# Affine output in the PSUM bank of its transposes, the fold's splits on one engine and in two halves, two score tiles on either side of a down tile

## The chip, the core and the metric

One NeuronCore of a Trainium2 chip. The metric is the device time in microseconds of one execution of the whole program. The engines work side by side and wait for each other through semaphores: TensorE (PE, multiplies matrices and transposes, writes into PSUM), VectorE (DVE), ScalarE (ACT), GpSimd (POOL, cannot reach PSUM) and SyncE (SP, issues the transfers). PSUM has eight banks; the kernel uses them as two rings of four, `ring` and `acc`.

## The reference

A macaron block on x of shape [2, 512, 256] in float32: half a feed-forward network, attention, half the same feed-forward network, each with a residual.

```python
x = x + 0.5 * ffn(layernorm(x))      # ffn: hidden = fwht(silu(x @ W1.T) * (x @ W3.T)); out = hidden @ W2.T
x = x + attn(layernorm(x))
x = x + 0.5 * ffn(layernorm(x))
# attn, with h = layernorm(x) * ln_gamma + ln_beta, fused = h @ expand.T (query, key, linear, pre_gelu):
geglu = linear * gelu(pre_gelu)                        # 512 columns: 256 local, 256 value
scores = query @ key.T / sqrt(32) + softplus(pos_mult) * (k - q), causal
out = concat(geglu_local, softmax(scores) @ value) @ project.T
return x + out
```

W1 and W3 have 1024 rows; fwht is a Walsh-Hadamard transform of length 1024.

## The kernel before, in words

Each of the two batches (b) is four tiles of 128 tokens (i). Every float32 operand of a product is held as a high part and a low part: ScalarE copies the value into a rounded type (high), VectorE subtracts that from the value (low), and TensorE adds three products. Every tile thus passes TensorE, ScalarE, VectorE, and only then is it an operand.

`steps()` writes out one order of tiles, STEPS, and TensorE, ScalarE and VectorE each walk through that list; an instruction that waits holds everything behind it on its engine. The kinds: `t` transposes a normalized tile into the lower half of an `acc` bank; `up` makes two 128x512 products (two `ring` banks) which are gated into a chunk of the hidden layer; `had` multiplies 512 columns of the mixed second weight by the Hadamard matrix; `down` multiplies the hidden layer by W2; `qk`, `loc`, `val` are the attention's projections; `score`, `pt` (probabilities transposed), `av`, `open`, `out` the rest. A bank of `acc` is reused by the tile four places later, once the tile in it is released.

**The fold.** The transform is applied to W2 once, not to the hidden layer. POOL does two stages of butterflies on 1024-column rows, VectorE the third (`last_mixing`, L695, four pieces of 512 columns), each piece is split into high (`split_w2s` on ScalarE, L545) and low (pieces 0 and 1 on VectorE, L701; pieces 2 and 3 on POOL in halves, L509). All four high copies stand behind step up(0,1,0), that is feed-forward 0, batch 1, chunk 0. A `had` step multiplies one piece on TensorE; ScalarE copies the result (L653) and VectorE subtracts (L924), which gives two of the eight chunks of W2 that down(0,0,0) needs. The second half of the gating of an `up` chunk (ScalarE's copy L571 and VectorE's subtraction L805) is held back by one step where the next step is of a kind in `deferred`; in front of a `had` step it is done first. The transfer of the attention's weights waits for the last low piece, since it lands in the same memory.

**The affine step.** For attention's `t` tiles, x * gamma + beta goes from PSUM into one of two SBUF buffers `hfull`: even tiles by ScalarE (L605), odd ones by VectorE (L818), two instructions of 128 columns. The high copy (L614) and low subtraction (L832) read that buffer. From the third tile on, the affine step waits until the low part of the tile two before is done. `hfull` also holds the zeros that TensorE multiplies at the start (`warm`).

**The scores.** Batch 0's `score` tiles 0 to 3 (128, 256, 384, 512 columns) stand between down(0,1,2) and down(0,1,3). VectorE negates, biases and takes the row's least (L854); ScalarE's four exponentials (L590) stand behind score tile 3, VectorE's reciprocal and scaling (L862, L864) likewise. After down(0,1,3), VectorE adds the tile to the residual (L872, L874) and takes batch 1's statistics (L727 to L736); POOL takes the root (L455); VectorE's normalizing (L745) of batch 1 stands behind its gate (L799) of loc(0,0,0), and this gate behind ScalarE's Gelu (L564), whose table is loaded behind the exponentials. The transposes t(1,1,0) to t(1,1,3) follow the two `loc` tiles on TensorE, then val(0,0,0) to val(0,0,3) and pt(0,0,0) to pt(0,0,2). POOL meanwhile adds the outer norm to the residual (`add_outer`, L464, L468).

Of the kernel before, what the change touches and what calls it, by code (L numbers as in the profile page):

```python
# [31 lines left out]
P = 128  # L32
B, S, D, H = 2, 512, 256, 1024
QK, EXP = D // 8, 2 * D
NT = S // P
# [34 lines left out]
def steps():  # L70

    def first_ffn():
        up, t = [tiles("up", 0, b, NC) for b in range(B)], [tiles("t", n, 1 - n) for n in range(B)]
        had = tiles("had", 0, 0)
        return (tiles("t", 0, 0) + up[0][:6] + t[0][:2] + up[0][6:7] + t[0][2:] + up[0][7:] + up[1][:EARLY - 1]
                + had[:2] + up[1][EARLY - 1:EARLY] + had[2:] + tiles("down", 0, 0) + up[1][EARLY:5] + t[1][:2]
                + up[1][5:6] + t[1][2:] + up[1][6:])  # L90

    def attention():

        down, t = tiles("down", 0, 1), tiles("t", 1, 1)
        loc, val, score, pt, av = ([tiles(kind, 0, b, n) for b in range(B)] for kind, n in
                                   (("loc", KD), ("val", NT), ("score", NT), ("pt", NT), ("av", KD)))
        return ([("qk", 0, 0, 0)] + down[:3] + score[0] + down[3:]
                + loc[0] + t + val[0] + pt[0][:3] + [("qk", 0, 1, 0)] + pt[0][3:]
                + loc[1][:1] + av[0][:1] + loc[1][1:] + score[1] + av[0][1:] + val[1][:2] + pt[1] + val[1][2:])

    def outputs():

        head, tail, t = tiles("open", 0, 1), tiles("out", 0, 1), tiles("t", 2, 0)
        return (alternate(tiles("open", 0, 0), tiles("out", 0, 0)) + tiles("av", 0, 1, KD)
                + head[:2] + t[:1] + tail[:1] + t[1:2] + tail[1:2] + head[2:3] + t[2:3] + tail[2:3] + t[3:]
                + head[3:] + tail[3:])

    def second_ffn():
        up = [tiles("up", 1, b, NC) for b in range(B)]
        return (up[0][:4] + alternate(tiles("t", 2, 1), up[0][4:]) + up[1][:1] + tiles("down", 1, 0)  # L110
                + up[1][1:] + tiles("down", 1, 1))

    return first_ffn() + attention() + outputs() + second_ffn()


STEPS = steps()

W2S_SPLITS_AFTER = {("up", 0, 1, 0): (0, 1, 2, 3)}
DVE_W2S_SPLITS = 2
ATT_SPLITS_AFTER = {("down", 0, 0, 1): (0,), ("down", 0, 0, 2): (1, 2), ("down", 0, 0, 3): (3,),  # L120
                    ("up", 0, 1, 3): (4,), ("up", 0, 1, 5): (5,), ("up", 0, 1, 6): (6,)}

# [3 lines left out]
def deferred(following):  # L126


    return following[0] in ("up", "loc", "val", "t")


def numbered(kinds):
# [80 lines left out]
def build_macaron(nc, x_d, w13_d, w2_d, expand_d, proj_d, const_d, gb_d, pos_d, out_d):  # L213
    with ExitStack() as ctx:
# [25 lines left out]
        gated = sb("gated", [P, GATE_BUFS, S])  # L240
        outer = sb("outer_norm", [P, 2, D])
        normed = sb("normed", [P, NT, D])
        hfull = sb("affine_T", [P, 2, D])
        bias = sb("position_bias", [P, S])
        const = sb("const", [P, 2 * P + 2])
        ident, had = const[:, 0:P], const[:, P:2 * P]
        qmask, kmask = const[:, 2 * P:2 * P + 1], const[:, 2 * P + 1:2 * P + 2]
        HADR = sb("hadamard", [P, P], F32R)
        gb = sb("gamma_beta", [P, 2 * KD])
        warm = hfull[:, 0].bitcast(mybir.dt.bfloat16)  # L250
        NS = len(STATS)
        bn = sb("bn", [P, NS * NT, 6])
        mv = sb("mean_var", [P, NS * NT, 2])
# [18 lines left out]
        ident_set, ident_ready = sem("ident_set"), sem("ident_ready")  # L272
        w13_hi, w13_lo, pool_w13_lo = sem("w13_hi"), sem("w13_lo"), sem("pool_w13_lo")
        w2_mixed, w2_last_mixed = sem("w2_mixed"), sem("w2_last_mixed")
        w2s_hi, w2s_split, pool_w2s_split = sem("w2s_hi"), sem("w2s_split"), sem("pool_w2s_split")
        w2_hi, w2_lo, had_ready = sem("w2_hi"), sem("w2_lo"), sem("had_ready")
        att_hi, att_split = sem("att_hi"), sem("att_split")
        act_ready, gate_ready, gate_hi, gate_lo = sem("act_ready"), sem("gate_ready"), sem("gate_hi"), sem("gate_lo")
# [28 lines left out]

        def w2s_piece(n):

            return (w2s_split, n + 1) if n < DVE_W2S_SPLITS else (pool_w2s_split, 2 * (n - DVE_W2S_SPLITS + 1))  # L310

        def product_tile(s):

# [11 lines left out]

        def acc_bank(s):
            return acc[:, ACC_PLACES[s] % 4]

        def filled(s):

# [98 lines left out]
        @block.gpsimd  # L429
        def _(pool):  # L430
            nc.gpsimd.memset(minus_half[:], -0.5).then_inc(half_ready, 1)
            nc.gpsimd.memset(hfull[:, 0], 0.0).then_inc(warm_ready, 1)
            nc.gpsimd.memset(ident, 1.0).then_inc(ident_set, 1)
            pool.wait_ge(ident_set, 1)
            nc.gpsimd.affine_select(out=ident, in_=ident, compare_op=ALU.is_equal, fill=0.0, base=0,
# [66 lines left out]
            pool.wait_ge(w2_mixed, NC)  # L502
            for c in (0, 1, 4, 5):
                butterfly(1, c)
            for n in range(DVE_W2S_SPLITS, NC * D // SPLIT):
                pool.wait_ge(w2s_hi, n + 1)
                for half in range(2):
                    r = slice(n * SPLIT + half * D, n * SPLIT + (half + 1) * D)
                    nc.gpsimd.tensor_tensor(w2s[:, 1, r], w2_raw[:, 1, r], w2s[:, 0, r].bitcast(F32),  # L509
                                            ALU.subtract).then_inc(pool_w2s_split, 1)  # L510

            pool.wait_ge(rel_ready, 1)
            pool.wait_ge(pos_slope, 3)
            nc.gpsimd.tensor_scalar(bias[:], bias[:], pos[:, 5:6], None, ALU.mult).then_inc(rel_ready, 1)
# [12 lines left out]
        def _(act):  # L527
# [65 lines left out]
            def transposed_high(s):  # L593
                _, f, b, i = s
                xt_free(act, s)
                if f == 1:
                    a = NT * b + i
                    if a % 2 == 0:

                        act.wait_ge(*filled(s))  # L600
                        if a >= 2:
                            act.wait_ge(xt_lo, NORMED[s] - 1)
                        for k in range(KD):
                            c = slice(k * P, (k + 1) * P)
                            nc.scalar.activation(hfull[:, 0, c], acc_bank(s)[:, c], ACT.Identity, scale=gb[:, k:k + 1],  # L605
                                                 bias=gb[:, KD + k:KD + k + 1]).then_inc(affine_even, 1)
                        act.wait_ge(affine_even, KD * (a // 2 + 1))
                    else:
                        act.wait_ge(affine_odd, KD * (a // 2 + 1))
                    src = hfull[:, a % 2]  # L610
                else:
                    act.wait_ge(*filled(s))
                    src = acc_bank(s)[:, 0:D]
                nc.scalar.activation(XT[:, b, 0, :, i * P:(i + 1) * P], src.rearrange("p (k m) -> p k m", k=KD),  # L614
                                     ACT.Copy).then_inc(xt_hi, 1)
# [7 lines left out]
            for s in STEPS:  # L623
# [6 lines left out]
                if kind == "t":  # L630
                    if s == ("t", 1, 0, 0):
                        act.wait_ge(gb_in, 16)
                    transposed_high(s)
                    if s == ("t", 0, 0, 1):
                        split_w13(1)
                    if s == ("t", 0, 0, NT - 1):
                        split_w13(2)
                        split_w13(3)
                if pending:
                    gate_high(pending)  # L640
                pending = s if kind in ("up", "loc", "val") else None
# [6 lines left out]
                    split_w2s(n)  # L648
                for n in ATT_SPLITS_AFTER.get(s, ()):
                    split_att(n)  # L650
                if kind == "had":
                    act.wait_ge(*filled(s))
                    nc.scalar.activation(W2[:, 2 * i:2 * i + 2, 0, :],  # L653
                                         acc_bank(s).rearrange("p (c d) -> p c d", d=D), ACT.Copy).then_inc(w2_hi, 1)
                if kind == "qk":
                    act.wait_ge(*filled(s))
                    if b:
# [26 lines left out]
        def _(dve):  # L684
# [123 lines left out]
            def affine(s):  # L808

                a = NT * s[2] + s[3]  # L810
                dve.wait_ge(*filled(s))
                if a == 1:
                    dve.wait_ge(gb_in, 16)
                else:
                    dve.wait_ge(xt_lo, NORMED[s] - 1)
                for k in range(KD):
                    c = slice(k * P, (k + 1) * P)
                    nc.vector.tensor_scalar(hfull[:, 1, c], acc_bank(s)[:, c], gb[:, k:k + 1],  # L818
                                            gb[:, KD + k:KD + k + 1], ALU.mult, ALU.add).then_inc(affine_odd, 1)
                dve.wait_ge(affine_odd, KD * (a // 2 + 1))  # L820

            def transposed_low(s):
                _, f, b, i = s
                n = NORMED[s]
                if f == 1:
                    a = NT * b + i
                    source = hfull[:, a % 2]
                else:
                    source = acc_bank(s)[:, 0:D]
                dve.wait_ge(xt_hi, n + 1)  # L830
# [54 lines left out]
            for n, s in enumerate(STEPS):  # L885
# [6 lines left out]
                if kind == "t":  # L892
# [10 lines left out]
                        split_w13(1)  # L903
                    if s == ("t", 0, 0, NT - 1):
                        split_w13(2)
                if pending:
                    gate_low(pending)
                pending = s if kind in ("up", "loc", "val") else None
# [3 lines left out]
                    ffn_normalize(0, 1)  # L912
                if s == ("up", 0, 0, NC - 1):
                    dve.wait_ge(w2_mixed, 2 * NC)
                    for m in range(NC * D // SPLIT):
                        last_mixing(m)
                if s == ("up", 0, 1, 0):
                    for m in range(DVE_W2S_SPLITS):
                        split_w2s(m)
                if s == ("had", 0, 0, 3):  # L920
                    position_magnitude()
                if kind == "had":
                    dve.wait_ge(w2_hi, i + 1)
                    nc.vector.tensor_tensor(W2[:, 2 * i:2 * i + 2, 1, :],  # L924
                                            acc_bank(s).rearrange("p (c d) -> p c d", d=D),
                                            W2[:, 2 * i:2 * i + 2, 0, :].bitcast(F32), ALU.subtract).then_inc(w2_lo, 1)
                for m in ATT_SPLITS_AFTER.get(s, ()):
                    split_att(m)
                if kind in ("down", "out"):
# [237 lines left out]
```

## Time and profile before

| | us |
|---|---|
| three runs | 205.29, 205.68, 205.74 (median 205.68) |
| profiled execution | 205.63, of which the span from the first to the last instruction is 203.9 |
| busy: TensorE / VectorE / ScalarE / GpSimd | 195.3 / 135.3 / 96.8 / 54.1 |

Start times below are counted from the first instruction. A row of the timeline gives start, length from first to last, engine, source line, operation, result and operands, count, and in brackets the idle time of the engine ahead of it and what ended that. Instructions of one engine overlap a little: what counts for a chain is the distance from start to start. A matmul's modelled end lies after the start of the next.

### The profile page before, as it was taken

The numbers are of one execution on the slowest core, as the hardware profiler recorded it, in microseconds if no ns is written. First come the engines' busy times: TensorE is split into PE (matmuls) and PEld (weight loads), VectorE is DVE, ScalarE is ACT, GpSimd is POOL, SyncE is SP. The second block draws the span as 40 slices with busy tenths as digits, with TensorE's granted clock in tenths as the row PEclk, the third lists the DMA queues.
The fourth block names the chain that finished last, engine by engine and source line by source line (L and its number), as shares of the span: only waits on it lengthen the run. The fifth ranks groups of instructions, "written<-read, shape, count | busy, mean of one in ns | idle before, by whom it ended". The sixth has DMA issues, their size and how long they took to land.

```text
span 203.9 us, 2885 instructions
## 1 busy us (share of the span) xinstructions
PE 195.3 (96%) x981; PEld 160.6 (79%) x981; DVE 135.3 (66%) x323; ACT 96.8 (47%) x193; POOL 54.1 (27%) x61
## 2 busy tenths in 40 slices
PE   7899999799999998999899999999999999999994
PEld 2598888578888887888688889688888888888883
DVE  3759678985699854989668788784864522355521
ACT  2476465569039561757758912234563301433200
POOL 3279694900659700089200002010000000000000
PEclk9999999999999999999999999999999999999999
DMA  5990000071000020000200000000000011000011
GB/s 171 361 303 5 0 2 0 2 298 39 0 0 0 3 51 0 0 6 0 51 0 0 5 0 0 0 2 3 0 0 0 0 55 51 0 0 0 3 51 51
DMA packets 4798, 7.72 MB, mean 38 GB/s; under 512 B 816, under 2 KB 3248, under 8 KB 4528
## 3 DMA queue, kind: packets, MB, share of 16 engines
q1 hardware_dynamic: 4352, 7.15, 10.7%
q10 hardware_dynamic: 432, 0.39, 0.6%
q8 instruction: 8, 0.13, 0.3%
q14 instruction: 6, 0.05, 0.1%
HBM read 5.97 MB, written 1.05 MB: 34 GB/s over the span
## 4 chain that ended last, share of the span: by engine, by line
PE 72%; DVE 15%; POOL 6%; DMA 2%; issue 2%; ACT 1%; SPq 0%; DVEq 0%
PE ring L971 43%; PE acc L971 26%; POOL w_raw L487 2%; DMA w_raw<-w_in 2%; POOL w_raw L485 2%; DVE normed L745 2%; PE acc L1004 1%; DVE bn L727 1%; DVE hidden_T L805 1%; DVE normed_T L832 1%; DVE residual L872 1%; DVE gated L799 1%; DVE w_raw L695 1%; DVE residual L874 1%; DVE w_prod_split L701 1%
## 5 line engine op out<-in xcount | busy, mean ns | idle before, releaser
L971 PE MATMUL ring<-normed_T,w_split 128*128 128x512 f32 (+1 forms) x408 | 91.0, 380 | 0.4 <-DVE normed_T L832 0.4
L971 PEld LDWEIGHTS ring<-normed_T,w_split 128*128 128x128 f32 x408 | 72.5, 188 | 14.7 <-DVE normed_T L832 0.9
L564 ACT ACTIVATE gated<-ring 128x512 f32<-128x512 f32 (+1 forms) x44 | 24.2, 558 | 49.8 <-PE ring L971 48.5
L971 PE MATMUL acc<-w_split,hidden_T 128*128 128x512 f32 (+1 forms) x256 | 46.4, 341 | 0.5 <-DVE w_split L924 0.5
L971 PEld LDWEIGHTS acc<-w_split,hidden_T 128*128 128x128 f32 x256 | 39.5, 189 | 7.0 <-DVE w_split L924 1.0
L799 DVE TENSOR_TENSOR gated<-gated,ring 128x512 f32<-128x512 f32 (+1 forms) x38 | 23.6, 628 | 25.1 <-PE ring L971 23.9
L872 DVE TENSOR_TENSOR residual<-residual,acc 128x256 f32<-128x256 f32 x24 | 10.1, 419 | 22.4 <-PE acc L971 22.3
L805 DVE TENSOR_TENSOR hidden_T<-gated,hidden_T 128x512 fp32r<-128x512 f32 x30 | 21.5, 716 | 3.9 <-ACT hidden_T L571 3.5
L571 ACT ACTIVATE hidden_T<-gated 128x512 fp32r<-128x512 f32 x30 | 18.8, 627 | 10.6 <-DVE gated L799 10.0
L448 POOL TENSOR_TENSOR rstd<-var_eps,minus_half 128x4 f32<-128x4 f32 x5 | 5.4, 1076 | 37.2 <-DVE var_eps L736 37.1
L971 PE MATMUL acc<-proj_split,hidden_T 128*128 128x512 f32 x64 | 13.1, 348 | 0.3 <-DVE hidden_T L941 0.2
L971 PE MATMUL ring<-expand_split,normed_T 128*128 128x512 f32 x48 | 11.7, 396 | 0.0
L971 PE MATMUL ring<-normed_T,expand_split 128*128 128x512 f32 x48 | 11.6, 394 | 0.0
L614 ACT ACTIVATE normed_T<-acc 128x256 fp32r<-128x256 f32 x16 | 5.9, 380 | 11.8 <-PE acc L1004 11.8
L971 PEld LDWEIGHTS acc<-proj_split,hidden_T 128*128 128x128 f32 x64 | 9.8, 189 | 2.2 <-DVE hidden_T L941 0.5
L464 POOL TENSOR_SCALAR outer_norm<-residual,mean_var,rstd 128x256 f32<-128x256 f32 x8 | 11.2, 1406 | 0.2
L727 DVE BATCH_NORM_STATS2 bn<-residual 128x6 f32<-128x256 f32 x24 | 8.5, 413 | 3.6 <-DMA residual<-x_in 3.4
L874 DVE TENSOR_TENSOR residual<-residual,acc 128x256 f32<-128x256 f32 x24 | 10.1, 421 | 0.8
L971 PEld LDWEIGHTS ring<-normed_T,expand_split 128*128 128x128 f32 x48 | 8.8, 188 | 1.7
L971 PEld LDWEIGHTS ring<-expand_split,normed_T 128*128 128x128 f32 x48 | 8.8, 188 | 1.7
L1004 PE MATMUL acc<-const,normed 128*128 128x128 f32 x48 | 7.8, 274 | 0.7 <-DVE normed L745 0.5
L1004 PEld LDWEIGHTS acc<-const,normed 128*128 128x128 f32 x48 | 5.9, 140 | 3.2 <-issue 1.4
(86 smaller groups left out, 203.9 us busy)
## 6 DMA issues: line engine op xcount, KB each, us to landing
w_raw<-w_in SPq DMA_DIRECT2D x7, 256.0 KB, 4.6
w_raw<-expand_in SPq DMA_DIRECT2D x1, 1152.0 KB, 5.2
w_raw<-w_in SPq DMA_DIRECT2D x1, 1024.0 KB, 6.9
out<-residual SPq DMA_DIRECT2D x8, 128.0 KB, 1.7
residual<-x_in SPq DMA_DIRECT2D x6, 128.0 KB, 6.3
w_raw<-proj_in SPq DMA_DIRECT2D x1, 512.0 KB, 6.1
normed<-normed SPq DMA_DIRECT2D x4, 128.0 KB, 2.2
residual<-x_in ACTq DMA_DIRECT2D x2, 128.0 KB, 2.9
```

The source lines that it names most:

```text
L448: nc.gpsimd.tensor_tensor(rstd[:, c], ve[:, c], minus_half[:], ALU.pow).then_inc(rstd_ready, 1)
L464: nc.gpsimd.tensor_scalar(outer[:, t % 2], X[:, b, t], mv[:, c, 0:1], rstd[:, c:c + 1], ALU.subtract, ALU.mult).then_inc(outer_ready, 1)
L564: nc.scalar.activation(gated[:, n % GATE_BUFS, 0:w], ring_bank(s)[:, 0:w], ACT.Silu if s[0] == "up" else ACT.Gelu).then_inc(act_ready, 1)
L571: nc.scalar.activation(gate_dst(s, 0), product_tile(s), ACT.Copy).then_inc(gate_hi, 1)
L614: nc.scalar.activation(XT[:, b, 0, :, i * P:(i + 1) * P], src.rearrange("p (k m) -> p k m", k=KD), ACT.Copy).then_inc(xt_hi, 1)
L727: nc.vector.bn_stats(bn[:, first + m], X[:, b, t]).then_inc(bn_done, 1)
L799: nc.vector.tensor_tensor(product_tile(s), gated[:, n % GATE_BUFS, 0:w], linear, ALU.mult)\
L805: nc.vector.tensor_tensor(gate_dst(s, 1), product_tile(s), gate_dst(s, 0).bitcast(F32), ALU.subtract)\
L872: nc.vector.tensor_tensor(X[:, b, t], X[:, b, t], acc_bank(s)[:, D:2 * D], ALU.add).then_inc(x_half, 1)
L874: nc.vector.tensor_tensor(X[:, b, t], X[:, b, t], acc_bank(s)[:, 0:D], ALU.add).then_inc(x_done, 1)
L971: return nc.tensor.matmul(out, stationary, moving, start=start, stop=stop)
L1004: ins = nc.tensor.transpose(acc_bank(s)[:, c], normed[:, s[3], c], ident)
```

## The change

It has four parts. (1) The affine result goes into the upper half of the tile's own `acc` bank instead of `hfull`, the two waits for the buffer go, and `warm` gets a tile of its own. (2) VectorE makes all four low pieces of the fold; POOL makes none. The pieces go in two halves: mixing 0 and 1, low 0 and 1, mixing 2 and 3, all behind up(0,0,7), then low 2 and 3 behind up(0,1,0); ScalarE's high copies 0 and 1 move ahead by a step. (3) `had` joins the kinds in `deferred`, and the copy and the subtraction of a `had` tile move ahead of the held-back gating of the `up` chunk before. (4) score tiles 2 and 3 of batch 0 come after down(0,1,3).

```diff
-        return ([("qk", 0, 0, 0)] + down[:3] + score[0] + down[3:]
+        return ([("qk", 0, 0, 0)] + down[:3] + score[0][:2] + down[3:] + score[0][2:]
-W2S_SPLITS_AFTER = {("up", 0, 1, 0): (0, 1, 2, 3)}
-DVE_W2S_SPLITS = 2
+W2S_SPLITS_AFTER = {("up", 0, 0, 7): (0, 1), ("up", 0, 1, 0): (2, 3)}
 def deferred(following):
-    return following[0] in ("up", "loc", "val", "t")
+    return following[0] in ("up", "loc", "val", "t", "had")
-        hfull = sb("affine_T", [P, 2, D])
-        warm = hfull[:, 0].bitcast(mybir.dt.bfloat16)
+        warm = sb("warm", [P, 512], mybir.dt.bfloat16)
         def w2s_piece(n):
-            return (w2s_split, n + 1) if n < DVE_W2S_SPLITS else (pool_w2s_split, 2 * (n - DVE_W2S_SPLITS + 1))
+            return w2s_split, n + 1
+        def affine_out(s):
+            return acc_bank(s)[:, D:2 * D]
 # GpSimd
-            nc.gpsimd.memset(hfull[:, 0], 0.0).then_inc(warm_ready, 1)
+            nc.gpsimd.memset(warm[:], 0.0).then_inc(warm_ready, 1)
-            for n in range(DVE_W2S_SPLITS, NC * D // SPLIT):
-                pool.wait_ge(w2s_hi, n + 1)
-                for half in range(2):
-                    r = slice(n * SPLIT + half * D, n * SPLIT + (half + 1) * D)
-                    nc.gpsimd.tensor_tensor(w2s[:, 1, r], w2_raw[:, 1, r], w2s[:, 0, r].bitcast(F32), ...
 # ScalarE
-                        if a >= 2:
-                            act.wait_ge(xt_lo, NORMED[s] - 1)
-                            nc.scalar.activation(hfull[:, 0, c], acc_bank(s)[:, c], ACT.Identity, scale=gb[:, k:k + 1],
+                            nc.scalar.activation(affine_out(s)[:, c], acc_bank(s)[:, c], ACT.Identity, scale=gb[:, k:k + 1],
-                    src = hfull[:, a % 2]
+                    src = affine_out(s)
                 # moved from behind the next line to ahead of it: the copy of a had tile into W2
                 if pending:
                     gate_high(pending)
 # VectorE
-                else:
-                    dve.wait_ge(xt_lo, NORMED[s] - 1)
-                    nc.vector.tensor_scalar(hfull[:, 1, c], acc_bank(s)[:, c], gb[:, k:k + 1],
+                    nc.vector.tensor_scalar(affine_out(s)[:, c], acc_bank(s)[:, c], gb[:, k:k + 1],
-                    source = hfull[:, a % 2]
+                    source = affine_out(s)
                 # moved likewise ahead of gate_low(pending): the subtraction of a had tile
                 if s == ("up", 0, 0, NC - 1):
                     dve.wait_ge(w2_mixed, 2 * NC)
-                    for m in range(NC * D // SPLIT):
+                    for m in (0, 1):
+                        last_mixing(m)
+                    for m in (0, 1):
+                        split_w2s(m)
+                    for m in (2, 3):
                         last_mixing(m)
                 if s == ("up", 0, 1, 0):
-                    for m in range(DVE_W2S_SPLITS):
+                    for m in (2, 3):
                         split_w2s(m)
```

## Rows read from the trace of the kernel before

**Rows 1.** Waits of TensorE: what waited, for whom, us in total, times, longest.
```profile
PE acc L971 <- DVE w_prod_split L701: 1.1, 2, 0.7
PE acc L1101 <- DVE probs_T L936: 0.8, 1, 0.8
PE acc L971 <- DVE residual L874: 0.6, 1, 0.6
PE acc L1004 <- DVE normed L745: 0.5, 1, 0.5
PE acc L971 <- DVE w_split L924: 0.5, 1, 0.5
```

**Rows 2.** Timeline of VectorE in the fold.
```profile
32.75 2.50 DVE L695 TENSOR_TENSOR w_raw<-w_raw 128x512 f32<-128x512 f32 x4 [0.35 <-POOL w_raw L487]
35.17 0.68 DVE L799 TENSOR_TENSOR gated<-gated,ring 128x512 f32<-128x512 f32 x1
...
36.37 2.36 DVE L701 TENSOR_TENSOR w_prod_split<-w_raw,w_prod_split 128x512 fp32r<-128x512 f32 x2
...
43.87 0.69 DVE L805 TENSOR_TENSOR hidden_T<-gated,hidden_T 128x512 fp32r<-128x512 f32 x1 [0.70 <-ACT hidden_T L571]
...
45.33 0.68 DVE L924 TENSOR_TENSOR w_split<-acc,w_split 128x512 fp32r<-128x512 f32 x1
```

**Rows 3.** Timeline of GpSimd in the fold, and at the end of its outer norms.
```profile
35.75 4.78 POOL L509 TENSOR_TENSOR w_prod_split<-w_raw,w_prod_split 128x256 fp32r<-128x256 f32 x4 [3.03 <-ACT w_prod_split L545]
...
97.53 0.83 POOL L468 TENSOR_TENSOR residual<-residual,outer_norm 128x256 f32<-128x256 f32 x1
```

**Rows 4.** Groups by shape: count, busy us, mean ns; ScalarE's copies in the fold.
```profile
L545 ACT ACTIVATE w_prod_split<-w_raw 128x512 fp32r<-128x512 f32 x4 | 2.2, 622 | 0.0
```

**Rows 5.** Timeline of TensorE from the scores to the fourth pt tile.
```profile
79.81 0.57 PE L971 MATMUL acc<-qk_rows 128*128 128x128 f32 x3
...
81.29 2.94 PE L971 MATMUL acc<-w_split,hidden_T 128*128 128x512 f32 x16
84.06 5.65 PE L971 MATMUL ring<-normed_T,expand_split 128*128 128x512 f32 x24
...
98.90 0.66 PE L1101 MATMUL acc<-const,w_raw 128*128 128x128 f32 x4 [0.81 <-DVE probs_T L936]
```

**Rows 6.** Timeline of VectorE over the same stretch.
```profile
80.02 0.42 DVE L872 TENSOR_TENSOR residual<-residual,acc 128x256 f32<-128x256 f32 x1 [1.96 <-PE acc L971]
...
81.36 0.56 DVE L854 CUSTOM_DVE_ANT_0 w_raw<-acc,position_bias 128x384 f32<-128x384 f32 x1
...
82.45 0.16 DVE L862 RECIPROCAL soft_stats<-soft_stats 128x1 f32<-128x1 f32 x1
...
84.44 0.41 DVE L872 TENSOR_TENSOR residual<-residual,acc 128x256 f32<-128x256 f32 x1
...
87.21 0.68 DVE L799 TENSOR_TENSOR gated<-gated,ring 128x512 f32<-128x512 f32 x1
88.38 1.38 DVE L745 TENSOR_SCALAR normed<-residual,mean_var,both_norms 128x256 f32<-128x256 f32 x4 [0.48 <-POOL both_norms L455]
89.82 0.69 DVE L799 TENSOR_TENSOR gated<-gated,ring 128x512 f32<-128x512 f32 x1
...
92.95 0.41 DVE L832 TENSOR_TENSOR normed_T<-affine_T,normed_T 128x256 fp32r<-128x256 f32 x1
93.48 0.73 DVE L818 TENSOR_SCALAR affine_T<-acc,gamma_beta 128x128 f32<-128x128 f32 x2
...
97.36 1.29 DVE L805 TENSOR_TENSOR w_prod_split<-gated,w_prod_split 128x256 fp32r<-128x256 f32 x2
```

**Rows 7.** Timeline of ScalarE: last exponential, table load and Gelu behind it.
```profile
82.63 0.71 ACT L590 ACTIVATE w_raw<-w_raw,soft_stats 128x512 f32<-128x512 f32 x1
...
83.45 1.28 ACT L564 ACT_TABLE_LOAD   x1
85.65 0.60 ACT L564 ACTIVATE gated<-ring 128x512 f32<-128x512 f32 x1 [0.92 <-PE ring L971]
```

More of the change, by code:

```diff
@@ L274, in build_macaron @@
         w2_mixed, w2_last_mixed = sem("w2_mixed"), sem("w2_last_mixed")
-        w2s_hi, w2s_split, pool_w2s_split = sem("w2s_hi"), sem("w2s_split"), sem("pool_w2s_split")
+        w2s_hi, w2s_split = sem("w2s_hi"), sem("w2s_split")
         w2_hi, w2_lo, had_ready = sem("w2_hi"), sem("w2_lo"), sem("had_ready")
@@ L504, in _ @@
                 butterfly(1, c)
-            for n in range(DVE_W2S_SPLITS, NC * D // SPLIT):
-                pool.wait_ge(w2s_hi, n + 1)
-                for half in range(2):
-                    r = slice(n * SPLIT + half * D, n * SPLIT + (half + 1) * D)
-                    nc.gpsimd.tensor_tensor(w2s[:, 1, r], w2_raw[:, 1, r], w2s[:, 0, r].bitcast(F32),
-                                            ALU.subtract).then_inc(pool_w2s_split, 1)
             pool.wait_ge(rel_ready, 1)
@@ L638, in _ @@
                         split_w13(3)
+                if kind == "had":
+                    act.wait_ge(*filled(s))
+                    nc.scalar.activation(W2[:, 2 * i:2 * i + 2, 0, :],
+                                         acc_bank(s).rearrange("p (c d) -> p c d", d=D), ACT.Copy).then_inc(w2_hi, 1)
                 if pending:
@@ L650, in _ @@
                     split_att(n)
[L651 to L654, printed above, removed]
                 if kind == "qk":
@@ L825, in transposed_low @@
                 if f == 1:
-                    a = NT * b + i
-                    source = hfull[:, a % 2]
+                    source = affine_out(s)
                 else:
@@ L905, in _ @@
                         split_w13(2)
+                if kind == "had":
+                    dve.wait_ge(w2_hi, i + 1)
+                    nc.vector.tensor_tensor(W2[:, 2 * i:2 * i + 2, 1, :],
+                                            acc_bank(s).rearrange("p (c d) -> p c d", d=D),
+                                            W2[:, 2 * i:2 * i + 2, 0, :].bitcast(F32), ALU.subtract).then_inc(w2_lo, 1)
                 if pending:
@@ L921, in _ @@
                     position_magnitude()
[L922 to L926, printed above, removed]
                 for m in ATT_SPLITS_AFTER.get(s, ()):
```

## The prediction

> **What bounds the kernel now.** I read the waits of TensorE first, then the timelines around the long ones. TensorE is busy for 195.3 of 203.9 us, so only a place where it waits can give or take time, and the list of its waits is short [rows 1]: 1.1 us in the fold for VectorE's low pieces and 0.5 us there for the folded weights, 0.6 us at the fourth score tile, 0.8 us at the fourth pt tile. The reader is to see in rows 1 that each ends on a VectorE instruction. So the change is worth what it does to two VectorE chains: the fold (32.75 to 46.01 in the timeline) and the stretch from down(0,1,3) to the pt tiles (84.44 to 98.65). Between them, and from 98.90 to the end, TensorE works almost without a gap and passes on whatever shift it gets. All times below are on the clock of the old trace.
>
> **The fold.** What ends it is VectorE's last had subtraction, 45.33 + 0.68 = 46.01 [rows 2]; the last two chunks of down(0,0,0) wait for it. Work with the distance from start to start: four mixings and then the gate, (35.17 - 32.75) / 4 = 0.605 us for 512 columns with GpSimd quiet. The two low pieces took 2.36 / 2 = 1.18 each [rows 2], because GpSimd made its own four half pieces beside them, 4.78 / 4 = 1.2 each [rows 3].
>
> After the change VectorE has, from the same start 32.75, in this order: mixings 0 and 1, lows 0 and 1, mixings 2 and 3, gate and gating low, lows 2 and 3, gate, gating low, had low 0, gating low, had low 1, gate, had low 2, gating low, had low 3. That is 19 instructions of 512 columns: 4 mixings, 4 lows, 3 gates, 4 gating lows, 4 had lows. 19 x 0.605 = 11.50, and the last one's length goes 0.08 beyond its distance: 44.33. Two waits for ScalarE come on top. Low 0 needs mixing 0 (ends 33.44) and ScalarE's copy of 0.62 [rows 4], with hand-overs 34.13, where VectorE is free at 33.96: 0.17. The last gating low needs ScalarE's copy of the gate's product (0.68 + 0.62 and hand-overs of 0.07 after the gate's start) while VectorE has 1.21 of work: 0.16. End: 44.66, or 46.01 - 44.66 = 1.35 earlier. The old order, with two instructions fewer, lost more in four places: the two slowed lows 1.15, a gating low slowed in the same way, and the wait of 0.70 in which VectorE sat until ScalarE had copied the gate [rows 2]; that one goes because the had subtraction now stands in it.
>
> TensorE is not the limit: its own work, with the waits of rows 1 taken out, is at the last two chunks by 46.01 - 1.6 = 44.4. **Bounds:** at most the 1.6 us that TensorE waits there; at least 0.75, if two more hand-overs of half the 0.70 size turn up in an order that changes engine 8 times. I take 1.35, since every duration in it is a row. The transfer of the attention's weights, which waits for the last low piece, starts earlier by about as much. ScalarE's copies 0 and 1, moved past the Silu of up(0,1,0), delay that Silu; the gate that needs it now starts at 36.6 on VectorE anyway.
>
> **The scores.** TensorE first: down(0,1,3) starts behind two scores at about 79.81 + 0.24 = 80.05, takes 84.06 - 81.29 = 2.77 and ends at 82.82; two scores of 0.42 together follow, and loc(0,0,0) starts at 83.24, 0.82 earlier than 84.06 [rows 5]. The wait of 0.6 is gone. But what is queued behind the moved tiles? VectorE takes down(0,1,3) 0.21 after TensorE leaves it (80.02 against 79.81): 83.03. Adding it and batch 1's statistics take 87.21 - 84.44 = 2.77 [rows 6]: 85.80. Only now come score tiles 2 and 3, 82.45 - 81.36 = 1.09: 86.89, and reciprocals and scalings, 84.44 - 82.45 = 1.99: 88.88. In the old order these 3.1 us ran beside down(0,1,3); now VectorE idles there for 1.5 us. ScalarE's last exponential follows the last score: 87.01. Its table load starts 83.45 - 82.63 = 0.82 later and takes 1.28, the Gelu of loc(0,0,0) 0.60 [rows 7]: 89.71, where the old one started at 85.65 after 0.92 of idling. VectorE's gate of loc(0,0,0) moves from 87.21 to 89.76, and batch 1's normalizing, which stands behind that gate, to 90.36 instead of 88.38. GpSimd's root, for which it waited 0.48 [rows 6], is ready long before. Four tiles at (1.38 - 0.41) / 3 = 0.32 and the gate of loc(0,0,1) starts at 91.66 instead of 89.82: **1.84 late**. TensorE, through with its loc tiles at 83.24 + 5.5 = 88.74, gets its first normalized tile at 90.36 + 0.41 = 90.77: a new wait of 2.0 us at t(1,1,0).
>
> From that gate to the fourth pt tile VectorE is the bound in both kernels: at 98.90 TensorE had waited 0.8 for it [rows 1, 5]. So the lateness there counts, less two savings. The second odd affine step waited for the low of the tile two before to be complete: 93.48 - 92.95 - 0.34 = 0.19, which goes with `hfull` [rows 6]. And the two last gating lows took 1.29 [rows 6], where two of 256 columns back to back take 0.41 + 0.33 = 0.74; of the 0.55 over I give 0.23 to ScalarE's copy, which stays, and 0.32 to GpSimd, whose last addition (97.53 to 98.36 [rows 3]) overlaps them. GpSimd's additions wait for the first normalized tile, at 90.77 about where they began before, so GpSimd ends as before and VectorE now comes through 1.5 us after it. 1.84 - 0.19 - 0.32 = **1.33 late**. **Bounds:** 0.9, if no subtraction in the stretch meets GpSimd; 2.1, if all meet it as before and the PSUM writes below cost.
>
> **The rest.** The affine step in PSUM as such: the trace of before has no instruction that reads and writes one bank. VectorE's gate into PSUM is as long as into SBUF, so I take nothing; the other end is twice the streaming part, (0.68 - 0.41) / 2 = 0.135 per 128 columns [rows 2, 6], and four such instructions of VectorE stand on the chain: 0.54. In batch 0 the step is off the path. The zeros for the first products move to another tile; if writing them took longer, TensorE's later wait of 0.5 for the first normalized tile would hide it [rows 1].
>
> **Sum.** -1.35 + 1.33 = -0.02 on the profiled 205.63, which stands 0.05 below the median 205.68: **205.6 us, no change that can be measured**. Two opposite shifts of over 1 us each cancel.
>
> **The rivals.** *Faster, the middle costs less.* GpSimd and VectorE miss each other for the whole stretch (0.9 late) and the fold gives 1.5: 205.0. For it: the affine subtractions no longer read two SBUF operands. Against: ScalarE and VectorE hand over at every val tile. Further out, ScalarE's late Gelu holds nothing: then fold and score wait add to -1.9: 203.7. Against that stands the order of VectorE, in which normalizing is behind that gate. *Slower, reading and writing one bank.* VectorE's four affine instructions at t(1,1,1) and t(1,1,3) take 0.135 longer each: 206.1; it decides from 0.11 each. No row speaks either way. *Slower, the fold gives less.* ScalarE, whose had copy 1 now waits behind the copy of the gated up(0,1,1), becomes the bound of the had steps: 0.75 instead of 1.35, 206.2. Against: VectorE has two instructions to do in that time. *Slower, VectorE is shut out for whole GpSimd instructions.* Each of the two loc gating lows would wait out a GpSimd step, 0.6 more each as the lows in the fold had [rows 2, 3], less the 0.2 already in: 206.6. The Trainium skill (SBUF — State Buffer, section "Who interferes with whom") states more: the second to start is blocked until the first ends. The trace does not go that far, as the fold's lows lost about half of a GpSimd instruction.
>
> **How the numbers follow.** Under 0.2% (0.41 us) a measurement of this kernel can't tell from no change. Forecast 0.45, of which 0.34 lies within 205.2 to 206.0, 0.06 below, 0.05 above. Faster rival 0.26, of which 0.06 the far one. Bank 0.12 (0.03 still within), fold 0.11 (0.01 within), shut out 0.06. Faster 0.06 + 0.26 = 0.32; same 0.34 + 0.04 = 0.38; slower 0.05 + 0.09 + 0.10 + 0.06 = 0.30. The range from 204.6 to 206.5 leaves out the far faster case and most of the last one. The forecast's own range is 205.1 to 206.1.
>
> **What would show it.** In the trace after: no wait of TensorE for w_prod_split; the fold's last L924 over by 44.7, down(0,0,0) 1.3 earlier; VectorE's lows at 0.6 each. At the scores no wait for the residual, and in its place about 2 us of TensorE waiting for `normed` at t(1,1,0), with the table load near 87.8 - 1.35. The wait at the fourth pt tile stays near 0.8. Wrong if TensorE does not wait at t(1,1,0), or if the had steps still wait over 1 us.

## The result, and the profile after

The changed kernel takes 207.08 us (median of 4, 206.40 to 207.49) against 205.49 for the kernel before on the same chip: ratio 1.0066, 95% interval 1.0035 to 1.0096. It is slower by 1.6 us in the medians (1.4 by the ratio), where I forecast no change and a range that ended at 206.5. Its profiled execution is its shortest: 206.40, span 204.7, which is 0.8 more than the profiled execution before.

First the waits of TensorE after the change, to be laid beside [rows 1].

```profile
PE acc L998 <- DVE normed L738: 3.1, 2, 2.1
PE ring L965 <- POOL warm L434: 1.4, 1, 1.4
PE acc L965 <- DVE w_split L898: 0.6, 2, 0.4
PE ring L965 <- DVE normed_T L822: 0.4, 1, 0.4
PE acc L965 <- DVE hidden_T L935: 0.2, 1, 0.2
PE acc L998 <- DVE residual L864: 0.2, 1, 0.2
```

The waits for `w_prod_split` and the 0.6 at the scores are gone, as forecast. The wait for `normed` has one new piece of 2.1 us (the rest is at the start, in the warm-up). What I had not forecast is a line that is missing: the 0.8 us for `probs_T` at the fourth pt tile. There TensorE is the late one now.

Then VectorE in the fold, beside [rows 2], from its timeline:

```profile
34.08 1.30 DVE L694 TENSOR_TENSOR w_prod_split<-w_raw,w_prod_split 128x512 fp32r<-128x512 f32 x2
...
43.89 0.68 DVE L898 TENSOR_TENSOR w_split<-acc,w_split 128x512 fp32r<-128x512 f32 x1
```

Two low pieces now take 1.30 us together, where they took 2.36. The last had subtraction ends at 44.57, forecast 44.66.

TensorE from the scores to the fourth pt tile, beside [rows 5]:

```profile
78.17 0.40 PE L965 MATMUL acc<-qk_rows 128*128 128x128 f32 x2
78.41 2.94 PE L965 MATMUL acc<-w_split,hidden_T 128*128 128x512 f32 x16
...
81.59 5.64 PE L965 MATMUL ring<-normed_T,expand_split 128*128 128x512 f32 x24
89.29 2.15 PE L998 MATMUL acc<-const,normed 128*128 128x128 f32 x8 [2.06 <-DVE normed L738]
91.08 6.58 PE L965 MATMUL ring<-expand_split,normed_T 128*128 128x512 f32 x24
97.50 0.82 PE L1095 MATMUL acc<-const,w_raw 128*128 128x128 f32 x6
...
99.71 0.65 PE L1095 MATMUL acc<-const,w_raw 128*128 128x128 f32 x4
```

Read the starts. The scores are 1.64 earlier than before (79.81), the loc tiles 2.47 earlier (84.06). The fourth pt tile is 0.81 later (98.90), and that 0.8 stays to the end of the span. So 3.3 us are lost between 81.59 and 99.71. 24 val products take 97.50 - 91.08 = 6.42, about 0.9 longer than the same 24 in the kernel before, 95.88 - 90.34 = 5.54:

```profile
90.34 5.71 PE L971 MATMUL ring<-expand_split,normed_T 128*128 128x512 f32 x24
95.88 0.82 PE L1101 MATMUL acc<-const,w_raw 128*128 128x128 f32 x6
```

This is not a wait, it is a slower engine, as the table by stretches shows (third number from the end: the granted clock of TensorE, 1.00 being 2.4 GHz):

```profile
core 0: us, PE busy (x) PEld busy (x) DVE busy (x) ACT busy (x) POOL busy (x), PEclk, DMA share, GB/s
87.20:89.40 2.20, 0.14 (x2) 0.14 (x2) 1.49 (x5) 1.92 (x4) 0.73 (x2) 1.00 0.00 0
89.40:92.90 3.50, 3.42 (x12) 2.55 (x12) 3.47 (x9) 2.33 (x7) 3.42 (x4) 0.52 0.04 9
92.90:97.50 4.60, 4.60 (x21) 3.71 (x20) 4.25 (x11) 3.06 (x9) 3.30 (x4) 1.00 0.00 0
```

TensorE waits from 87.2 to 89.3, and in this trace, as it starts again, its clock stands at 0.52, that is the level of 1.2 GHz, until 92.9. One such fall makes the mean clock of an execution 0.992: 3.5 of 204.7 us at about half. The Trainium skill (TensorE: Matmul & The Clock Gate, section "Part 1: The HAM clock gate") calls the low level the one that an idle engine falls back to, lifted by activity; the trace agrees in kind, with 0.52 behind 2.06 us of waiting.

VectorE in that stretch, beside [rows 6], and below it GpSimd's first addition and ScalarE's table load, beside [rows 7]:

```profile
84.16 0.55 DVE L844 CUSTOM_DVE_ANT_0 w_raw<-acc,position_bias 128x384 f32<-128x384 f32 x1
...
86.83 0.60 DVE L854 TENSOR_SCALAR w_raw<-w_raw,soft_stats 128x512 f32<-128x512 f32 x1
88.13 0.69 DVE L792 TENSOR_TENSOR gated<-gated,ring 128x512 f32<-128x512 f32 x1 [0.71 <-ACT gated L559]
88.74 1.79 DVE L738 TENSOR_SCALAR normed<-residual,mean_var,both_norms 128x256 f32<-128x256 f32 x4
90.44 0.68 DVE L792 TENSOR_TENSOR gated<-gated,ring 128x512 f32<-128x512 f32 x1
...
98.12 0.42 DVE L792 TENSOR_TENSOR gated<-gated,ring 128x256 f32<-128x256 f32 x1 [0.61 <-ACT gated L559]
98.46 1.00 DVE L798 TENSOR_TENSOR w_prod_split<-gated,w_prod_split 128x256 fp32r<-128x256 f32 x2
99.37 1.08 DVE L930 TENSOR_TENSOR probs_T<-acc,probs_T 128x128 fp32r<-128x128 f32 x3
```
```profile
89.29 0.76 POOL L470 TENSOR_TENSOR residual<-residual,outer_norm 128x256 f32<-128x256 f32 x1 [1.47 <-DVE normed L738]
```
```profile
86.20 1.28 ACT L559 ACT_TABLE_LOAD   x1
```

The order is the forecast one, nearly to the tenth: with the 1.64 taken off, normalizing was due at 88.72 and starts at 88.74, and the table load was due at 86.19. Two things are not as forecast. The four normalizings take 1.79 instead of 1.38, because GpSimd's addition at 89.29 falls among them: the third, at 89.38, takes 0.82 alone. And near the end VectorE waits 0.61 for the last val tile: TensorE has become the bound.

### The profile page after: what moved, and what is told of

It reads as the page before. It is cut to its first block, busy times and chain, and to the rows that moved or that the text cites. A ratio compares the mean times of both kernels' runs of the same rounds, so it can differ in the third digit from the quotient of the medians.

```text
span 204.7 us, 2880 instructions
## 1 busy us (share of the span) xinstructions
PE 195.6 (96%) x981; PEld 161.2 (79%) x981; DVE 134.4 (66%) x325; ACT 97.5 (48%) x193; POOL 48.7 (24%) x57
## 4 chain that ended last, share of the span: by engine, by line
PE 76%; DVE 12%; POOL 5%; ACT 2%; issue 2%; DMA 1%; DVEq 0%; ACTq 0%
PE ring L965 45%; PE acc L965 27%; PE acc L998 3%; POOL w_raw L489 2%; DVE bn L720 2%; POOL w_raw L487 2%; DVE normed L738 1%; DMA residual<-x_in 1%; PE acc L1095 1%; DVE residual L862 1%; DVE residual L864 1%; DVE w_raw L688 1%; DVE w_prod_split L694 1%; DVE w_split L898 1%; DVE gated L792 1%
## 5 line engine op out<-in xcount | busy, mean ns | idle before, releaser
L798 DVE TENSOR_TENSOR hidden_T<-gated,hidden_T 128x512 fp32r<-128x512 f32 x30 | 20.8, 692 | 3.2 <-ACT hidden_T L566 2.8
L607 ACT ACTIVATE normed_T<-acc 128x256 fp32r<-128x256 f32 x24 | 9.0, 385 | 13.6 <-PE acc L998 12.0
L965 PE MATMUL ring<-expand_split,normed_T 128*128 128x512 f32 x48 | 12.5, 416 | 0.0
L998 PE MATMUL acc<-const,normed 128*128 128x128 f32 x48 | 8.8, 296 | 3.3 <-DVE normed L738 3.1
L822 DVE TENSOR_TENSOR normed_T<-acc,normed_T 128x256 fp32r<-128x256 f32 x24 | 9.9, 421 | 2.4 <-ACT normed_T L607 2.2
L965 PEld LDWEIGHTS ring<-expand_split,normed_T 128*128 128x128 f32 x48 | 9.5, 203 | 2.0
```

The source lines that it names most:

```text
L798: nc.vector.tensor_tensor(gate_dst(s, 1), product_tile(s), gate_dst(s, 0).bitcast(F32), ALU.subtract)\
L822: nc.vector.tensor_tensor(XT[:, b, 1, :, c], source.rearrange("p (k m) -> p k m", k=KD), XT[:, b, 0, :, c].bitcast(F32), ALU.subtract).the ...
L965: return nc.tensor.matmul(out, stationary, moving, start=start, stop=stop)
L998: ins = nc.tensor.transpose(acc_bank(s)[:, c], normed[:, s[3], c], ident)
```

## The experiments

Theory A: the wait of 2.1 us at t(1,1,0) lets TensorE's clock fall, and that is what turns a change of no worth into a slower one. Theory B: VectorE's lateness costs it all, the clock fell on work that was waiting anyway. Theory C: the fold or the PSUM writes lose something that the trace hides. Each ratio is against the kernel before on the same chip, with its 95% interval in brackets; a clock is the mean granted clock of one execution.

**The scores put back.**

```diff
-        ... + down[:3] + score[0][:2] + down[3:] + score[0][2:]
+        ... + down[:3] + score[0] + down[3:]
```

> The changed kernel with batch 0's four score tiles together again ahead of down(0,1,3); fold, deferral and PSUM affine as changed. Theory A (the new 2.1 us wait of TensorE at t(1,1,0) lets its clock fall to 0.5 for 3.4 us, and this is what makes the changed kernel slower; fold and affine gain 1.5 to 1.8): no wait at t(1,1,0), granted clock 1.000, 203.8 us (203.4 to 204.2). Theory B (VectorE's late chain behind the gate of loc(0,0,0) alone costs it, the clock little): the same here, it does not tell A from B. Theory C (the fold or the PSUM writes lose something the trace hides): 205.5 or more.

204.22 us against 205.81: 0.9917 [0.9902, 0.9932], clock 0.998 or above in all six. The new wait is gone and the old one at the fourth pt tile is back, as TensorE's rows show:

```profile
88.45 1.03 PE L998 MATMUL acc<-const,normed 128*128 128x128 f32 x8
...
97.45 0.66 PE L1095 MATMUL acc<-const,w_raw 128*128 128x128 f32 x4 [0.45 <-DVE probs_T L930]
```

0.4 above what A expected at the centre and just outside its range, 1.6 below the kernel before on its own chip. It rules out C: everything lost is lost by the move of two score tiles. This version beats both kernels.

**The wait filled.**

```diff
+                if s == ("t", 1, 1, 0):
+                    for _ in range(9):
+                        mm(acc_bank(s), warm[:, 0:P], warm[:], True, True)
```

> The changed kernel, and TensorE makes nine 128x512 bf16 products of zeros (about 1.9 us) into the free bank of t(1,1,0) while it waits for the normalized tile. Nothing else moves. Theory A: clock 1.000 throughout, transposes at the same time, val at 0.23 us a product, 205.7 us (205.3 to 206.2), 1.0 to 1.7 less than the changed kernel. Theory B: the clock was only on work that VectorE held up anyway: within 0.3 of the changed kernel, 207.0. Theory C: 207.0.

205.96 us: 1.0015 [0.9994, 1.0036]. Eleven of twelve executions kept a clock of 0.998 or 1.000; the twelfth fell to 0.992 and took 208.23. TensorE in the trace, in which one of the nine products is not recorded, and the clock over the stretch:

```profile
87.78 1.89 PE L965 MATMUL acc<-warm 128*128 128x512 bf16 x8
89.67 0.82 PE L998 MATMUL acc<-const,normed 128*128 128x128 f32 x4
...
91.31 5.73 PE L965 MATMUL ring<-expand_split,normed_T 128*128 128x512 f32 x24
96.87 0.82 PE L1098 MATMUL acc<-const,w_raw 128*128 128x128 f32 x6
...
99.28 0.65 PE L1098 MATMUL acc<-const,w_raw 128*128 128x128 f32 x4 [0.20 <-DVE probs_T L930]
```
```profile
86.00:92.00 6.00, 5.60 (x27) 3.29 (x27) 5.18 (x14) 5.20 (x10) 4.34 (x4) 1.00 0.01 3
```

The work that counts starts no earlier. Only the clock is different: 24 val products in 96.87 - 91.31 = 5.56 against 6.42, and VectorE is the bound at the pt tile again, by 0.20. The filled kernel stands at 1.0015, +0.15 us in the medians; the changed one at 1.0066 and, measured again below, 1.0055, +1.59 and +1.22. So the fall of the clock costs 0.8 to 1.0 us by the ratios and 1.1 to 1.4 by the medians. A holds; B, by which filling should have changed nothing, falls.

**The move of the scores alone.**

```diff
 # on the kernel before
-        ... + down[:3] + score[0] + down[3:]
+        ... + down[:3] + score[0][:2] + down[3:] + score[0][2:]
```

> The kernel before with only the score tiles 2 and 3 moved behind down(0,1,3). Theory A: wait of about 2 us at t(1,1,0) and clock below 1 for 3.4 us; TensorE's 0.8 earlier start goes, so 208.3 us (207.8 to 209.0), 2.8 slower than before. Theory B: the lateness without the clock, 1.85: 207.3. Theory C: 205.5 to 206, the move itself costs little.

208.17 us: 1.0126 [1.0089, 1.0162]. In its six executions lateness and clock come apart. Three kept 1.000 and took 207.56, 207.68 and 208.03, about 1.9 over before, which is B's 1.85 for the lateness alone. Two at 0.992 took 208.31 and 208.75, that is 0.6 and 1.1 over the middle one of the three. The sixth, the one profiled (0.984, 210.41), is 2.7 over it and fell twice: at the first had tiles, where TensorE had waited 1.28 us instead of 0.7, and at t(1,1,0), where it had waited 2.05. The granted clock is again the third number from the end of the stretches:

```profile
38.17 0.71 PE L971 MATMUL acc<-w_prod_split,hadamard 128*128 128x512 f32 x2 [1.28 <-DVE w_prod_split L701]
```
```profile
39.60:43.00 3.40, 3.40 (x9) 2.61 (x9) 2.65 (x5) 1.61 (x4) 0.15 (x1) 0.53 0.63 203
94.00:97.40 3.40, 3.40 (x11) 2.78 (x10) 3.33 (x7) 2.49 (x6) 3.23 (x4) 0.50 0.00 0
```

So a fall costs about 0.6 to 1.4 us. It is not certain after such a wait, if the other executions, which have no trace, waited as long. That the median lies in A's range comes from a mixture of the two kinds: A expected the fall each time.

**Normalizing ahead of the gate.**

```diff
                     for t in range(NT):
                         probabilities(b, t)
+                    if b == 0:
+                        attention_normalize(1)
-                if s == ("loc", 0, 0, 0):
-                    attention_normalize(1)
```

> The changed kernel with VectorE's normalizing of batch 1 put behind the four scalings of the probabilities, ahead of its gate of loc(0,0,0), so that it no longer waits for the late Gelu. Theory A: normalizing starts 1.5 us earlier, TensorE's wait at t(1,1,0) shrinks to 0.6 us, the clock stays at 1.000, gate of loc(0,0,1) 1.3 earlier: 204.5 us (204.0 to 205.0). Theory B: only the 1.3 of the chain comes back: 205.8. Theory C: 206.5 or more.

205.70 us: 0.9990 [0.9972, 1.0008], one execution of twelve below a clock of 0.997. TensorE's wait shrank to 0.89 and the clock held, as expected, but the time is 1.2 over my number. VectorE's rows say why, and TensorE's what it waits for:

```profile
87.89 1.99 DVE L738 TENSOR_SCALAR normed<-residual,mean_var,both_norms 128x256 f32<-128x256 f32 x4
89.81 1.27 DVE L792 TENSOR_TENSOR gated<-gated,ring 128x512 f32<-128x512 f32 x2
```
```profile
88.67 0.72 PE L998 MATMUL acc<-const,normed 128*128 128x128 f32 x4 [0.89 <-DVE normed L738]
...
99.21 0.66 PE L1095 MATMUL acc<-const,w_raw 128*128 128x128 f32 x4 [0.87 <-DVE probs_T L930]
```

The gate of loc(0,0,0) still has to be done ahead of that of loc(0,0,1), so moving it behind the normalizing saves VectorE only its idle 0.71, and normalizing beside GpSimd takes 1.99, where it took 1.79 in the changed kernel. The wait at the pt tile is 0.87: VectorE's queue is the bound. The time is the one that B gave, 205.8, but not for B's reason, the 1.3 of the chain: the filled kernel, whose chain is as in the changed one, has 205.96 on the same chip, so that the shorter chain is worth about 0.3 and the rest came with the clock. What is left of VectorE's lateness I put down to the 3.1 us of logits and scalings behind the statistics, and not to the Gelu; no run takes them away alone.

**The changed kernel again**, unaltered, on the chip of the next three.

> The changed kernel once more, unaltered, beside the kernel before on one chip, for the spread of its executions. Theory A (clock falls in the wait at t(1,1,0), in most executions but not in all): median +1.2 us over before; executions with a granted clock near 0.992 at +1.2 to +1.8, those with 1.000, if there are any, at +0.1 to +0.4. Theory B (clock costs little, VectorE's lateness is all): no difference between executions of the two clocks, all at +1.3.

207.00 us: 1.0055 [1.0033, 1.0076]. All six executions have a clock of 0.992, as have the four of the first measurement; I expected an exception, there was none to compare with. The trace (an execution of 207.15, span 205.4) shows the same wait and another place of the fall:

```profile
89.60 0.73 PE L998 MATMUL acc<-const,normed 128*128 128x128 f32 x4 [2.06 <-DVE normed L738]
...
91.29 7.09 PE L965 MATMUL ring<-expand_split,normed_T 128*128 128x512 f32 x24
98.22 0.81 PE L1095 MATMUL acc<-const,w_raw 128*128 128x128 f32 x6
```
```profile
89.60:90.80 1.20, 0.88 (x6) 0.55 (x6) 1.20 (x4) 0.89 (x3) 1.20 (x2) 1.00 0.04 14
90.80:94.30 3.50, 3.50 (x11) 2.81 (x11) 3.46 (x9) 2.54 (x7) 3.33 (x4) 0.51 0.00 0
```

Here the clock stays at 1.00 for 1.2 us after the wait and is low from 90.8 to 94.3, so that more of the low stretch falls on val products: 98.22 - 91.29 = 6.93, against 6.42 in the first trace and 5.54 before. These 0.5, and the 0.31 by which its scores start later (78.48 against 78.17), are why the first profiled execution was 0.7 shorter.

**The fold alone.** On the kernel before, the parts 2 and 3 of the change:

```diff
-W2S_SPLITS_AFTER = {("up", 0, 1, 0): (0, 1, 2, 3)}
+W2S_SPLITS_AFTER = {("up", 0, 0, 7): (0, 1), ("up", 0, 1, 0): (2, 3)}
-    return following[0] in ("up", "loc", "val", "t")
+    return following[0] in ("up", "loc", "val", "t", "had")
 # all low pieces on VectorE; had copies and subtractions ahead of the held-back gating
```

> The kernel before with the fold's part alone: all low pieces on VectorE in two halves, had tiles' copies and subtractions ahead of the held-back gating. Scores and affine as before. Theory A: -1.45 us (-1.2 to -1.6) against before, clock 1.000. Theory C (the fold gives 0.75 or less, the rest comes from the affine step): -0.75.

204.25 us: 0.9919 [0.9903, 0.9936], or 1.67 less than 205.78 (1.3 to 2.0); in the medians it is 1.53. A expected 1.2 to 1.6. TensorE at the last chunks of down(0,0,0):

```profile
44.68 2.62 PE L970 MATMUL acc<-w_split,hidden_T 128*128 128x512 f32 x13 [0.42 <-DVE w_split L903]
```

The fold is the whole gain of the change, and 0.42 of waiting is left in it.

**The splits alone.** The same without the second half:

```diff
-    return following[0] in ("up", "loc", "val", "t", "had")
+    return following[0] in ("up", "loc", "val", "t")
 # had copies and subtractions behind the held-back gating, as before
```

> The same without the move of the had tiles' copies and subtractions (and without had among the deferred): only the low pieces on VectorE in two halves. Theory A: GpSimd's absence takes the 0.7 and 0.4 us waits at the first two had tiles away, the wait at the last two chunks of down(0,0,0) keeps about half of it back: -0.8 us (-0.5 to -1.1). Theory C: all of the gain is in the splits, the same as fold alone.

205.36 us: 0.9976 [0.9965, 0.9987], -0.5 us, the small end of A's range. The waits at the first had tiles went, and one wait took their place:

```profile
44.87 2.42 PE L970 MATMUL acc<-w_split,hidden_T 128*128 128x512 f32 x11 [1.49 <-DVE w_split L923]
```

1.49 us for the folded weights where it was 0.5. The move of the had copies and subtractions, together with the deferral in front of them, is what turns the splits' 0.5 into 1.7; the two were not separated. The clock stayed at 0.997 or above in all twelve.

**The affine step alone.** On the kernel before, part 1:

```diff
-        hfull = sb("affine_T", [P, 2, D])
+        def affine_out(s):
+            return acc_bank(s)[:, D:2 * D]
 # and the two waits for the buffer taken out, warm in a tile of its own
```

> The kernel before with the affine output in PSUM alone. Theory A: the drain wait before the second odd affine step and contention with GpSimd go, worth up to the 0.8 us wait at the fourth pt tile: -0.3 us (-0.1 to -0.5). Theory C (reading and writing one bank costs 0.1 or more an instruction): 0 to +0.5, and VectorE's affine instructions longer than 0.40 us each.

205.38 us: 0.9982 [0.9961, 1.0002], so -0.4, not told from nothing by its interval. One execution of twelve has a clock of 0.992 (207.40); it has no trace. The groups by shape (busy us, mean ns), the kernel before ahead of this one, show that reading and writing one bank costs VectorE about 0.01 us and ScalarE nothing, and the waits of TensorE where a gain would lie:

```profile
L605 ACT ACTIVATE affine_T<-acc,gamma_beta 128x128 f32<-128x128 f32 x8 | 3.2, 453 | 1.1 <-PE acc L1004 0.5 <-PE ring L971 0.5
L818 DVE TENSOR_SCALAR affine_T<-acc,gamma_beta 128x128 f32<-128x128 f32 x8 | 2.9, 402 | 0.1
...
L605 ACT ACTIVATE acc<-acc,gamma_beta 128x128 f32<-128x128 f32 x8 | 3.1, 427 | 1.1 <-PE acc L1001 1.1
L816 DVE TENSOR_SCALAR acc<-acc,gamma_beta 128x128 f32<-128x128 f32 x8 | 2.9, 411 | 0.0
```
```profile
PE acc L1098 <- DVE probs_T L933: 0.5, 1, 0.5
```

The wait at the fourth pt tile is 0.5 where it was 0.8. VectorE's affine instructions were 402 ns with the result in SBUF, ScalarE's 453.

**The wait filled less.**

```diff
-                    for _ in range(9):
+                    for _ in range(4):
```

> The changed kernel with four products of zeros (0.9 us) in the wait at t(1,1,0) in place of nine, so that about 1.2 us of it stays idle. Theory A, with the idle stretch alone deciding: 1.2 us is less than the 1.5 us wait that the splits-only kernel had at an unbroken clock of 1.000, so the clock holds in most executions and the time is as with nine, +0.15 us over before (0 to +0.5). Theory B (it is the light load of the whole stretch from the loc tiles to val, not the idle piece): clock 0.992 as in the changed kernel, +1.2.

206.10 us: 1.0013 [0.9986, 1.0039]; ten of eleven executions at 0.999 or 1.000, one at 0.992 (207.46). An idle piece of 1.09 us is left in front of the transposes, and the clock holds:

```profile
87.21 1.04 PE L965 MATMUL acc<-warm 128*128 128x512 bf16 x4
89.34 0.82 PE L998 MATMUL acc<-const,normed 128*128 128x128 f32 x4 [1.09 <-DVE normed L738]
```

Four products do what nine do, as A expected, and B's 0.992 is not there. But the four products shorten the idle piece and add work to the stretch at once, so the length of the one piece is not told apart from the idle time of the stretch as a whole.

## Why the prediction was wrong

The step that failed is in the middle part: "From that gate to the fourth pt tile VectorE is the bound in both kernels". I had the new wait of TensorE, 2.0 us forecast and 2.06 measured, and counted it as harmless beyond VectorE's lateness, because I let TensorE go on afterwards at its full rate. It fell to half its clock, at once or 1.2 us later, and lost 0.9 and 1.4 us in the val products of the two traces; at 98.12 it was VectorE that waited, 0.61, for the last val tile. No term of my sum and no rival had a clock in it. With the wait filled, the kernel stands at 1.0015 [0.9994, 1.0036], which is the forecast, in part by luck: the fold gave 0.2 to 0.3 more than forecast and VectorE was 0.4 later, and the two misses cancel.

- *The fold*: right in its mechanism, and in size at the edge of the interval. Last had subtraction forecast 44.66, measured 44.57; the gain forecast at 1.35, alone measured at 1.67 (1.3 to 2.0), 1.53 in the medians.
- *The scores on TensorE*: the wait of 0.6 gone, loc tiles 0.82 earlier relative to the scores, measured 2.47 - 1.64 = 0.83.
- *VectorE behind them*: normalizing and table load within 0.02 of the forecast. The gate of loc(0,0,1) was to be 1.84 late against the shifted clock and is 90.44 - 89.82 + 1.64 = 2.26. The missing 0.42 is one normalizing that was held up beside GpSimd's addition (1.79 against 1.38 for the four). I had GpSimd's contention only as a saving. The Trainium skill (SBUF — State Buffer, section "Who interferes with whom") has such an instruction, one input and the result in SBUF, among those that GpSimd can block for a whole instruction; the trace agrees in kind, not in size: the four normalizings grew by 0.41 beside an addition of 0.76, about half of it.
- *The savings at the end of the stretch*: the gating lows took 1.00 instead of 1.29, about the 0.32 that I gave to GpSimd; the second odd affine step no longer waited its 0.19 (it starts 93.68 - 93.34 = 0.34 behind the subtraction ahead of it, before 0.53).
- *The affine step*: nothing for reading and writing one bank, as taken: 411 to 414 ns against 402.
- *The rivals*: the bank rival falls. VectorE was not shut out for a whole GpSimd instruction: it was held up once, at another place, for about half of one. The fold gave more, not less. The faster rival was not near, but for a reason outside it: with the scores put back the change is 1.6 us faster.

Where the time went, by the ratios and by the medians: the fold gained 1.7 or 1.5, the affine step by itself up to 0.4 (on top of the fold nothing more, 0.9917 against 0.9919), the move of two score tiles gave back 2.0 or 1.7 by VectorE's order (from the scores put back, 0.9917 and 204.22, to the wait filled, 1.0015 and 205.96, of which the 0.6 us wait that it removed is already taken off) and 0.8 to 1.0 or 1.1 to 1.4 by the clock. What sets the moment at which the clock falls is open, and so is why it fell in all ten executions of the changed kernel and in three of six at most with the scores' move alone.

## What to carry to other kernels

A wait that takes the place of another is not worth the same length: one long idle piece of the engine that bounds the kernel can cost its clock as well, so shorten it or fill it with products that nobody reads, and price it before the move. When a tile is moved past another, list everything that each of the other engines does behind both tiles in its own order; here 3.1 us of VectorE's work that had run beside a down tile came to stand behind it. Take a change of several parts apart: two of these four are worth 1.6 us, and one spoils them.

## What the runs showed of the hardware

- After TensorE had waited 2.06 us its granted clock was 0.52 for 3.5 us, in one trace from its restart, in another from 1.2 us later; all ten executions of the changed kernel have a mean of 0.992. With a wait of 1.49 us (the splits alone) it fell in none of twelve, with 1.09 (four products) in one of eleven, with 0.89 (normalizing ahead) in one of twelve, and once, in a trace, behind 1.28. Single falls stand in kernels whose longest wait behind the start is 0.8 too: two of 61 executions of the kernel before on the three chips of the experiments (207.76 and 207.88) and one of twelve with the affine step alone. So the single ones can't be laid to these waits.
- A VectorE or ScalarE instruction that reads and writes the same PSUM bank is as fast as one that writes SBUF (411 against 402 ns) or a little faster (427 against 453).
- With GpSimd quiet, a subtraction of two SBUF operands of 512 columns takes 1.30 us for two; beside GpSimd's subtractions it took 2.36.
